# Layer 3's keys, values and products moved from VectorE to ScalarE and GpSimd, and expert gathers issued five blocks ahead

**Profiler page.** How to read it: one execution, slowest core, us unless ns; L and a number is a source line. 1 busy time by engine, 2 the same in 40 slices (tenths; PEclk the granted TensorE clock), 3 DMA queues, 4 the chain that set the end, 5 groups by cost and what they waited for, 6 DMA issues and landing times.

```text
span 1837.9 us, 27818 instructions
## 1 busy us (share of the span) xinstructions
PE 1569.6 (85%) x9882; PEld 1188.7 (65%) x9890; DVE 1058.8 (58%) x2954; ACT 905.9 (49%) x2034; POOL 390.2 (21%) x488
## 2 busy tenths in 40 slices
PE   7999957999499999999677799999998787885566
PEld 5677637999366767676437576677764676774444
DVE  7767743121566666676577555555555633115887
ACT  4888822332166666666368355555553012223366
POOL 1000012222233232333320100000001024443734
PEclk9999988999699999999888899999999899997889
DMA  5000048996300000000000200000001368883001
GB/s 164 2 1 2 1 138 327 332 326 222 112 7 7 7 7 7 7 1 1 1 1 1 87 7 7 6 7 7 1 1 58 124 196 260 276 274 105 1 12 35
DMA packets 57496, 143.92 MB, mean 78 GB/s; under 512 B 8208, under 2 KB 35088, under 8 KB 51088
## 3 DMA queue, kind: packets, MB, share of 16 engines
q1 hardware_dynamic: 49296, 123.80, 19.8%
q0 software_dynamic: 5952, 16.26, 2.5%
q10 hardware_dynamic: 2112, 2.10, 0.4%
HBM read 127.72 MB, written 14.42 MB: 77 GB/s over the span
## 4 chain that ended last, share of the span: by engine, by line
PE 64%; DVE 16%; ACT 6%; DMA 5%; issue 4%; POOL 3%; POOLq 1%; SPq 0%; DVEq 0%; ACTq 0%
PE bank L1425 8%; PE bank L1479 7%; PE bank L947 6%; PE bank L1492 6%; PE bank L997 5%; PE bank L1466 5%; PE bank L1429 5%; DMA e2a<-normed_h,e2a 4%; PE bank L1409 3%; PE bank L669 3%; PE bank L1831 2%; PE bank L685 2%; PE bank L700 2%; ACT p1f L1547 1%; PE bank L2044 1%
## 5 line engine op out<-in xcount | busy, mean ns | idle before, releaser
L1676 DVE TENSOR_REDUCE small<-bank 128x1 f32<-128x512 f32 x128 | 82.5, 686 | 108.8 <-PE bank L1479 108.8
L1016 ACT ACTIVATE e2a<-bank,WB 128x128 f32<-128x128 f32 x156 | 44.5, 368 | 194.0 <-PE bank L997 144.9
L1672 DVE CUSTOM_DVE_ANT_0 p1f<-bank,p1f 128x512 f32<-128x512 f32 x128 | 83.2, 687 | 81.0 <-PE bank L1479 81.0
L1550 ACT ACTIVATE p2f<-bank,small 128x512 f32<-128x512 f32 x128 | 86.8, 682 | 86.2 <-DVE small L1676 86.2
L741 ACT ACTIVATE l<-l,small 128x256 f32<-128x256 f32 x256 | 108.9, 502 | 32.5 <-DVE small L807 32.2
L1547 ACT ACTIVATE p1f<-p1f,small 128x512 f32<-128x512 f32 x128 | 91.2, 714 | 67.5 <-DVE small L1672 67.1
L399 POOL TENSOR_SCALAR rs<-mv 128x4 f32<-128x4 f32 x16 | 3.6, 225 | 567.2 <-DVEq L229 551.6
L807 DVE CUSTOM_DVE_ANT_0 l<-bank,small 128x256 f32<-128x256 f32 x256 | 90.8, 420 | 13.4 <-PE bank L685 12.5
L1425 PE MATMUL bank<-WA,HT 128*128 128x256 f32 x384 | 93.4, 387 | 4.9 <-DVE p1f L1617 4.9
L1561 ACT ACTIVATE p2f<-bank 128x512 f32<-128x512 f32 x128 | 75.1, 598 | 40.6 <-PE bank L1466 39.1
L1016 ACT ACTIVATE e0a<-bank,WB 128x128 f32<-128x128 f32 x128 | 36.5, 368 | 96.4 <-PE bank L997 96.4
(11 more groups left out here) (414 smaller groups left out, 3817.7 us busy)
## 6 DMA issues: line engine op xcount, KB each, us to landing
WB<-in_L2pack SPq DMA_DIRECT2D x39, 514.0 KB
WB<-in_L2pack SPq DMA_DIRECT2D x39, 512.0 KB
WB<-in_L0pack SPq DMA_DIRECT2D x16, 1028.0 KB
WB<-in_L0pack SPq DMA_DIRECT2D x16, 1024.0 KB
e0a<-in_L0pack SPq DMA_DIRECT2D x7, 1028.0 KB
e0a<-in_L0pack SPq DMA_DIRECT2D x7, 1024.0 KB
e2a<-given_y SPq DMA_DIRECT2D x8, 512.0 KB, 5.6
WB<-in_ctx ACTq DMA_DIRECT2D x4, 512.0 KB
```

The costliest lines, as they stand in the source:

```text
L1550: ins = a.e.activation(P, k.bank(x), ACT.Exp, bias=self.mx[:, m:m + 1], accum_out=self.sm[:, m:m + 1])
```

**Old kernel.**

- median of 3 executions: 1836.48 us (1834.88 to 1841.38)
- the profiled execution, its own time: 1839.67 us
- its span in the profile: 1837.9 us
- granted TensorE clock, mean: 0.942 of full speed
- TensorE matmuls busy: 1569.6 us, 85%
- VectorE, ScalarE, GpSimd busy: 1058.8, 905.9, 390.2 us
- chain that ended last: TensorE, VectorE, DMA: 64%, 16%, 5% of the span
- of it, gathers of layer 2's expert layer (DMA e2a<-normed_h,e2a): 4% of the span

**Task.**

```python
# layer 2, feed-forward: top 2 of 8 experts (layer 0: top 1, 1024 hidden)
logits = jnp.einsum('bsd,de->bse', x, Wg) + bg
probs = jax.nn.softmax(logits / TEMP, axis=-1)
vals, idx = jax.lax.top_k(probs, K)
...
h = jax.nn.gelu(jnp.einsum('bsd,edh->besh', x, W1) + b1[None, :, None, :], approximate=False)
out = jnp.einsum('besh,ehd->besd', h, W2) + b2[None, :, None, :]
y = jnp.einsum('bse,besd->bsd', gates, out)

# layer 3, attention: 8 batches, 16 heads of 16
K = _split_heads(_linear(k, wk_w, wk_b))     # k and v are the context
V = _split_heads(_linear(v, wv_w, wv_b))
score = jnp.einsum('bhqd,bhkd->bhqk', Q, K) / dk
attn = jnp.where(mask, -jnp.inf, score)
ctx = jnp.einsum('bhqk,bhkd->bhqd', attn, V)
```

**Change tried.** In layer 2's expert layer, ScalarE now copies keys, values and products from PSUM to SBUF, and GpSimd adds the biases and multiplies by the mask in SBUF, in place. The products of batches 0 and 1, with the keys and values of batches 2 and 3, are put before the one-hot matmuls in TensorE's order; GpSimd does its part for batches 0 to 3 ahead of the first gathers, and the rest behind the first three. In both expert layers a block's gather waits for the transpose of the block three before it, and it stands in GpSimd's order ahead of the scatter of the block five before it (three before).

```diff
--- before.py
+++ after.py
@@ -913,8 +913,11 @@
         t.e.matmul(bk[:, 256:256 + 8 * n], k.onesbb[:, :], self.selb, start=True, stop=True).then_inc(self.counted.sem, 1)
         for other in self.beside:
             other.next_pe(t)
+        for n in range(2):
+            for other in self.beside:
+                other.amid_pe(t, n)
         self.slots_pe(t)
-        for n in range(9):
+        for n in range(2, 8):
             for other in self.beside:
                 other.amid_pe(t, n)
         self.turn_pe(t, 0)
@@ -1005,6 +1008,9 @@
         a.wait_ge(self.routing, self.SHIFTED)
         a.e.activation(self.E, self.E, ACT.Exp).then_inc(self.exped.sem, 1)
         a.e.activation(self.first_gelu, k.nhalf[:, 0:1], ACT.Gelu)
+        for n in range(-2, 8):
+            for other in self.beside:
+                other.amid_ac(a, n)
         for i in range(self.nt):
             w, g = self.w[i % self.nwb], self.gb[i % 2]
             a.wait_ge(self.dn, i - 1)
@@ -1146,12 +1152,7 @@
         self.select(v)
         self.route(v)
         self.listed_dv(v)
-        for other in self.beside:
-            other.first_dv(v)
         self.worth(v)
-        for n in range(9):
-            for other in self.beside:
-                other.amid_dv(v, n)
         self.turn_dv(v, 0)
         self.turn_dv(v, 1)
         for i in range(nt):
@@ -1194,20 +1195,28 @@
         k, n = self.k, self.n
         self.fence.pass_(g, "po")
         self.norm.po(g)
+        for n in range(-2, 2):
+            for other in self.beside:
+                other.amid_po(g, n)
         g.wait_ge(self.named, 1)
         g.wait_ge(self.stored, 4)
         for i in range(3):
             self.gather(g, i)
+        for n in range(2, 8):
+            for other in self.beside:
+                other.amid_po(g, n)
+        for i in range(3, 5):
+            self.gather(g, i)
         g.wait_ge(self.named, 2)
         for i in range(self.nt):
-            if i + 3 < self.nt:
-                g.wait_ge(self.xt_t, i + 1)
-                self.gather(g, i + 3)
+            if i + 5 < self.nt:
+                self.gather(g, i + 5)
             g.wait_ge(self.yc, i + 1)
             g.e.indirect_dma_start(out=self.y, out_offset=bass.IndirectOffsetOnAxis(ap=self.place[:, i:i + 1], axis=0),
                                    in_=self.ys[i % 3], in_offset=None).then_inc(self.ay[i % 3].sem, 16)
 
     def gather(self, g, i):
+        g.wait_ge(self.xt_t, i - 2)
         g.e.indirect_dma_start(out=self.xs[i % 3], out_offset=None, in_=self.h,
                                in_offset=bass.IndirectOffsetOnAxis(ap=self.source[:, i:i + 1], axis=0)).then_inc(self.ax[i % 3].sem, 16)
...
@@ -2004,6 +2013,7 @@
         f = k.flag
         self.km, self.vm, self.qm = f("keys", 8), f("x3_vm", 8), f("queries", 8)
         self.kb, self.vb, self.qb = f("x3_kb", 8), f("x3_vb", 8), f("x3_qb", 8)
+        self.kc, self.vc, self.ac6 = f("x3_kc", 8), f("x3_vc", 8), f("x3_ac", 8)
         self.am, self.ad, self.cm, self.ca = f("x3_am", 8), f("x3_ad", 8), f("x3_cm", 8), f("x3_ca", 8)
         self.om, self.od, self.st, self.rn = f("outp", 8), f("x3_od", 8), f("ost", 8), f("orn", 8)
         self.yn, self.ya, self.res = f("oy", 8), f("oa", 8), f("res", 8)
@@ -2036,7 +2046,7 @@
 
         k, lo = self.k, b * 256
         t.wait_ge(*self.ready_w)
-        for h, w, flag, was in ((0, self.wk, self.km, self.kb), (1, self.wv, self.vm, self.vb)):
+        for h, w, flag, was in ((0, self.wk, self.km, self.kc), (1, self.wv, self.vm, self.vc)):
             bk = k.bank(2 * (b % 2) + h)
             t.wait_ge(was, b - 1)
             for a in range(2):
@@ -2054,42 +2064,50 @@
     def amid_pe(self, t, n):
 
         k, b = self.k, n
-        if b < 8:
-            K, V = self.Ks[b % 2], self.Vs[b % 2]
-            t.wait_ge(self.ad, b)
-            t.wait_ge(self.kb, b + 1)
-            t.wait_ge(self.vb, b + 1)
-            for c in range(2):
-                for a in range(2):
-                    ins = t.e.matmul(k.bank(6)[:, c * 128:(c + 1) * 128], K[:, a, c * 128:(c + 1) * 128], V[:, a, c * 128:(c + 1) * 128],
-                                     start=a == 0, stop=a == 1)
-            ins.then_inc(self.am.sem, 1)
+        K, V = self.Ks[b % 2], self.Vs[b % 2]
+        t.wait_ge(self.ac6, b)
+        t.wait_ge(self.kb, b + 1)
+        t.wait_ge(self.vb, b + 1)
+        for c in range(2):
+            for a in range(2):
+                ins = t.e.matmul(k.bank(6)[:, c * 128:(c + 1) * 128], K[:, a, c * 128:(c + 1) * 128], V[:, a, c * 128:(c + 1) * 128],
+                                 start=a == 0, stop=a == 1)
+        ins.then_inc(self.am.sem, 1)
         if b + 2 < 8:
             self.keys_pe(t, b + 2)
-        if b == 8:
-            t.wait_ge(self.ad, 8)
-
-    def keys_dv(self, v, b):
-        k = self.k
-        for h, dst, bias, done, flag in ((0, self.Ks, "bk", self.km, self.kb), (1, self.Vs, "bv", self.vm, self.vb)):
-            v.wait_ge(done, b + 1)
-            v.wait_ge(self.am, b - 1)
-            bk = k.bank(2 * (b % 2) + h)
-            v.e.tensor_tensor(dst[b % 2], bk.rearrange("p (a n) -> p a n", a=2),
-                              k.row(bias).rearrange("p (o n) -> p o n", o=1).to_broadcast([128, 2, 256]), ALU.add).then_inc(flag.sem, 1)
-
-    def first_dv(self, v):
-        for b in range(2):
-            self.keys_dv(v, b)
-
-    def amid_dv(self, v, n):
+        if b == 7:
+            t.wait_ge(self.ac6, 8)
+
+    def keys_ac(self, a, b):
+        k = self.k
+        for h, dst, done, flag in ((0, self.Ks, self.km, self.kc), (1, self.Vs, self.vm, self.vc)):
+            a.wait_ge(done, b + 1)
+            a.wait_ge(self.am, b - 1)
+            a.e.activation(dst[b % 2], k.bank(2 * (b % 2) + h).rearrange("p (a n) -> p a n", a=2), ACT.Copy).then_inc(flag.sem, 1)
+
+    def amid_ac(self, a, n):
         k, b = self.k, n
-        if b < 8:
-            v.wait_ge(self.am, b + 1)
-            v.e.tensor_tensor(self.As[b].rearrange("p (c n) -> p c n", c=2), k.bank(6)[:, 0:256].rearrange("p (c n) -> p c n", c=2),
-                              k.blk[:, :].rearrange("p (o n) -> p o n", o=1).to_broadcast([128, 2, 128]), ALU.mult).then_inc(self.ad.sem, 1)
+        if b >= 0:
+            a.wait_ge(self.am, b + 1)
+            a.e.activation(self.As[b], k.bank(6)[:, 0:256], ACT.Copy).then_inc(self.ac6.sem, 1)
         if b + 2 < 8:
-            self.keys_dv(v, b + 2)
+            self.keys_ac(a, b + 2)
+
+    def keys_po(self, g, b):
+        k = self.k
+        for dst, bias, done, flag in ((self.Ks, "bk", self.kc, self.kb), (self.Vs, "bv", self.vc, self.vb)):
+            g.wait_ge(done, b + 1)
+            g.e.tensor_tensor(dst[b % 2], dst[b % 2], k.row(bias).rearrange("p (o n) -> p o n", o=1).to_broadcast([128, 2, 256]),
+                              ALU.add).then_inc(flag.sem, 1)
+
+    def amid_po(self, g, n):
+        k, b = self.k, n
+        if b >= 0:
+            A = self.As[b].rearrange("p (c n) -> p c n", c=2)
+            g.wait_ge(self.ac6, b + 1)
+            g.e.tensor_tensor(A, A, k.blk[:, :].rearrange("p (o n) -> p o n", o=1).to_broadcast([128, 2, 128]), ALU.mult).then_inc(self.ad.sem, 1)
+        if b + 2 < 8:
+            self.keys_po(g, b + 2)
 
     def step_dv(self, v, i):
         if i == 0:
```

More of the change, by code:

```diff
@@ L1751, in next_pe @@
         pass
-    def first_dv(self, v):
-        pass
     def amid_pe(self, t, n):
         pass
-    def amid_dv(self, v, n):
+    def amid_ac(self, a, n):
+        pass
+    def amid_po(self, g, n):
         pass
```

**Effect.** New time over old: 0.9833, so faster.

The changed kernel takes 1807.15 us (median of 4, 1804.33 to 1808.91) against 1836.85 us (median of 4) of the kernel before: a ratio of 0.9833, with a 95% interval of 0.9810 to 0.9857. That is 29.7 us less. 1799 us was predicted, with a range of 1787 to 1815 us.

The account below looks back on a forecast made before the run. The prediction took TensorE's idle time ahead of layer 2's blocks and its waits for gathers within them as the time to recover: 1836.5 - 12 - 25 = 1799.5 us. It predicted 1799 us, range 1787 to 1815.

Parts of the forecast that it names:

- nearly three blocks: Layer 2's 39 blocks: a gather is issued once its buffer has been transposed, nearly three blocks ahead of its use.
- The gathers, predicted at 25 us: Layer 2's 39 blocks: nearly all of the 25.3 us that TensorE's transposes waited for gathers go, 25 us less.
- Layer 0, predicted at nothing: Layer 0's 23 blocks: hardly any TensorE wait for gathers, so no gain is counted.
- The move to ScalarE and GpSimd, predicted at 12 us: Ahead of layer 2's blocks: 9.3 us of products and keys fill TensorE's idle time; first transpose 12 us earlier.
- its way to end slower: Behind the list: GpSimd's additions, sharing memory access, run three times as long, 60 us for 33.5; about 1860 us; slower 0.02.
- GpSimd as no new limit behind the list: Layer 3's batches behind the list: GpSimd needs 3.3 us a batch, less than TensorE's 4.7 us, even with three gathers between.
- a faster first set of keys behind the list: First keys behind the list, which took 5.47 instead of 3.62 us, may run faster; no separate gain counted.
- other small losses: A little of the block time may turn into waits for weights or VectorE; taken as offset by faster first keys.
- the 37 us of the prediction: Whole kernel: 12 us ahead of layer 2's blocks and 25 us in them, taken from 1836.5 us.

Follow-up runs that it names:

- e2a: Not a follow-up run: a name in the profile row of the DMA that TensorE's weight loads waited for, beside normed_h; the text gives it no change or measured time.

**Why the prediction was right in direction and a little too low in time.**

**The main cause.** The kernel is faster because the gathers are issued earlier: with the gathers changed alone it took 1802.99 us against 1838.25 us. A gather stood in GpSimd's order right behind the scatter of the block four before it (0.30 us behind it in the timeline), and its rows came too late for TensorE: 24 of the 39 transposes waited for them, up to 3.1 us each, and started 5.2 us after the gather's issue in the median. The new order issues, at the same place, the gather of the block two further on. Two blocks of 3.73 us are 7.5 us, more than the longest wait. A transpose now starts 10.4 us after its gather's issue in the median, nearly three blocks, as the prediction said; none waits for a gather, and the 39 blocks take 153.4 us instead of 186.9.

**The gathers, predicted at 25 us.** The prediction took all of TensorE's waits for gathers in layer 2's blocks to go. The mechanism was right, the term was too small: the blocks gave 33.5 us. The 25.3 us were read from the row of TensorE's matmuls. The weight load of the transpose is what meets the wait first: in the kernel before, its row has more waits and more time (us in total, times, longest) over the same stretch, 1490 to 1720 us.

```profile
PEld bank L982 <- DMA e2a<-normed_h,e2a: 32.2, 24, 3.1
```

In the gathers of all stages the weight loads waited 39.5 us before and 7.1 us after: 32.4 us less, which with the blocks' 33.5 us agrees within 1.1 us. With the gathers changed alone the blocks took 151.7 us, 35.2 us less than before, so some 3 us of the gain don't stand in these waits; where they come from stays open.

**Layer 0, predicted at nothing.** Right: its blocks, from the first transpose to the end of the last bias addition, took 172.4 us before and 172.9 us after. From 280 to 450 us TensorE's matmuls were busy 162.02 us before and 162.34 us after, with the DMA engines busy to 90% and 91%.

**The move to ScalarE and GpSimd, predicted at 12 us.** This is the step that failed. The prediction took the length of the list (VectorE's work that says which token sits where, and that lets the gathers go) as given and counted the products and keys of layer 3 that leave the stretch behind it, up to the first transpose. That stretch did shrink, from 34.0 to 21.9 us, by the 12.1 us forecast. But the ten GpSimd operations put beside the list (12.38 us busy) held VectorE, whose chain of small operations sets when the list is done, and the list grew from 23.5 to 31.9 us. Net gain of the list and the stretch behind it: 3.7 us. With the move alone the kernel took 1837.03 us against 1838.25 us, no difference that can be measured; with the gathers changed too and GpSimd's operations cut to one column while the list runs (which leaves biases and masks out), the list took 23.5 us again, and the kernel 1794.20 us. The prediction had named this sharing of memory access, as its way to end slower, and had placed it in GpSimd's time behind the list (three times as long, 60 us). There it didn't happen: GpSimd's additions behind the list took 1.26 us; those of the same size elsewhere in the kernel before took 1.31 us. What was held was VectorE, ahead of the end of the list.

**GpSimd as no new limit behind the list.** The prediction put GpSimd's work for a batch at 3.3 us, under TensorE's 4.7. Right: keys and products followed each other every 4.35 us there, at TensorE's pace.

**The clock.** The prediction let a faster first set of keys behind the list offset other small losses, and it came out near even. That set took 4.54 us instead of 5.47, with a granted clock of 0.79 from 1453.0 to 1457.5 us against 0.66 from 1446.5 to 1452.0 us before. But the 16 matmuls of block 0's first layer took 3.61 us instead of 2.02: the granted clock was 0.54 there, near the lower of TensorE's two levels (1.2 and 2.4 GHz), and 1.00 before. With the move alone they took 3.61 us too (0.55); with the gathers alone, and with GpSimd's operations cut, 2.02 us (1.00 in both). So this loss of 1.6 us came with GpSimd's full operations beside the list. TensorE's last three idle times ahead of block 0 were 1.23, 0.47 and 0.68 us, but they were the same with the operations cut, so they are not what sets the two apart. Further back TensorE idled 5.32 us ahead of the one-hot matmuls in the whole change and 0.36 us with the operations cut; that this lowered the clock later is not shown.

**The sum.** In the profiled executions the blocks and the work ahead of them gave 33.5 + 3.7 = 37.2 us, the 37 us of the prediction, by an underrated and an overrated term that cancelled (25 against 33.5, and 12 against 3.7), which is luck. The medians gave 29.7 us, with an interval from 26 to 35 us, so the 1799 us were 8 us too low. What makes the pair of profiles differ more than the medians stays open; the start of the list alone varied by 9.7 us between the five traces.

**What to carry to other kernels.**

Ask of every prefetch behind what it stands in its engine's order, not only what it waits for: a gather that needs nothing but a free buffer was held by the scatter ahead of it, and two positions further up were worth 35 us. Before work goes to GpSimd, look at what VectorE does at the same time: an idle GpSimd is no free one when VectorE's chain of small operations sets the pace, since an operation of the chain may be held until a whole GpSimd operation is done. Read the waits of a transpose from the row of its weight load, which met them first here (32.2 us against 25.3 us in the row of the matmuls).

**What the runs showed of the hardware.**

- VectorE operations on 2 to 256 elements were held by a GpSimd tensor_tensor on 128x512 elements that had begun before them: 1.19 us instead of 0.17 for 8 elements, 1.38 instead of 0.42 for 256. A tensor_reduce beside such an addition wasn't held (0.42 us).
- As the times read, the hold goes both ways: two GpSimd additions, the first of which began inside VectorE's first operation on 1248 elements, took 3.21 us where two at the list's start took 2.54; VectorE's second operation of that size took 2.45 us, and 1.46 before. On the list, 12.38 - 2.53 = 9.85 us more of GpSimd's busy time cost VectorE 8.4 us.
- The traffic of the DMA engines rose to 348 GB/s with a busy share of 0.96 from 1520 to 1620 us (269 GB/s and 0.83 before) without a wait of TensorE for weights. The Trainium skill, "SBUF — State Buffer", section "A bandwidth-pool intuition that's wrong (but worth ruling out)", gives about 358 GB/s between HBM and one core; the trace, which counts the scatters too, comes within 3% of it. That this was the limit of the traffic is not shown.
